# Two pairs of key-maximum scores issued beside feed-forward items 14 and 15; lead of 8 parts in place of 12; first projection beside the seventh pair

### What does this kernel compute?

```python
x = x + ffn(layernorm(x))               # 2 experts, D_FF = 512, relu
...
q = (x @ Wq.T).reshape(b, t, 8, 32)     # x here is layernorm(x)
k = ((x @ Wkv_down.T) @ Wk_up.T).reshape(b, t, 8, 32)
v = ((x @ Wkv_down.T) @ Wv_up.T).reshape(b, t, 8, 32)
scores = einsum('bqhd,bkhd->bhqk', q, k) * 32 ** -0.5
attn = softmax(scores)                  # subtracts the maximum of each query over 2048 keys
x = x + einsum('bhqk,bkhd->bqhd', attn, v).reshape(b, t, 256) @ Wo.T
```

### Which lines change?

The first two pairs of parts go to items 14 and 15 of the feed-forward layer on TensorE and VectorE. LEAD goes from 12 to 8, so that there are 36 pairs in place of 38 and 440 single parts in the steps in place of 436. The 19 projections stand at pairs 7 to 34 in place of 4 to 36. The slots behind the 16th keep their distance from the first pair after the items.

```diff
-    LEAD = 12
+    LEAD = 8
...
+        EARLY = (14, 15)
+
+        def slot_behind(m):
+            n = m - len(EARLY)
+            return ITEMS + n // 2 if n >= 0 and n % 2 == 0 and ITEMS + n // 2 < SLOTS else None
...
-        N_AUX, AUX_FROM = len(AUX) + KB // 2, 4
+        N_AUX, AUX_FROM = len(AUX) + KB // 2, 7
...
             for m in range(WIDE):
-                if m % 2 == 0 and ITEMS + m // 2 < SLOTS:
-                    behind(ITEMS + m // 2)
+                if slot_behind(m) is not None:
+                    behind(slot_behind(m))
...
+            for i in range(ITEMS):
...
+                if i in EARLY:
+                    maximum(EARLY.index(i))
+                behind(i)
+            add_result(NB - 1)
...
-            for m in range(WIDE):
+            for m in range(len(EARLY), WIDE):
                 maximum(m)
...
+            def first_reduces(m):
+                c, col, j = part_of_maximum(first_part(m))
+                if m == 0:
+                    pe.wait_ge(s_rl, 2 * ITEMS)
+                    pe.wait_ge(s_stack[FIRST_QUERIES], 16 * 8)
+                    pe.wait_ge(s_lows[FIRST_QUERIES], 16 * 4)
...
+                reduces(m)
+
+            for i in range(ITEMS):
+                if i + 2 < ITEMS:
+                    hidden(i + 2)
+                down(i)
+                if i in TURNED2:
+                    turn_second(TURNED2.index(i) + 1)
+                if i in EARLY:
+                    first_reduces(EARLY.index(i))
+                behind(i)
...
-            pe.wait_ge(s_rl, 2 * ITEMS)
-            for m in range(WIDE):
...
+            for m in range(len(EARLY), WIDE):
+                first_reduces(m)
+                if slot_behind(m) is not None:
+                    behind(slot_behind(m))
                 a = aux_after(m)
```

More of the change, by code:

```diff
@@ L795, in behind @@
                     low_first(FIRST_QUERIES)
[L797 to L812, removed]
             def maximum(m):
@@ L852, in split @@
                 dve.sem_inc(s_maxed, 1)
+            for i in range(ITEMS):
+                for b in blocks_at(i, SUMMED):
+                    add_result(b)
+                if i + 1 < ITEMS:
+                    combine(i + 1)
+                if i in HALVED2:
+                    b = HALVED2.index(i) + 1
+                    low_half(1, b, TURN2[b])
+                if i in (0, 1):
+                    add_first(i + 2)
+                if i in (1, 2):
+                    variance(1, i + 1, i + 2)
+                if i in (2, 3):
+                    scale(1, i, i + 1)
+                if i in EARLY:
+                    maximum(EARLY.index(i))
+                behind(i)
+            add_result(NB - 1)
             def sum_block(u, n):
@@ L1068, in behind @@
                     first(FIRST_QUERIES)
[L1070 to L1076, removed]
             def turn(c):
@@ L1104, in reduces @@
                     turn(turned_after(m))
+            def first_reduces(m):
[4 more added lines that the diff above has]
+                    pe.wait_ge(s_lows[FIRST_QUERIES], 16 * 4)
+                if c == 0 and col == 0:
+                    pe.wait_ge(s_stack[FIRST_KEYS[j]], 16 * 8)
+                    pe.wait_ge(s_lows[FIRST_KEYS[j]], 16 * 4)
+                if m == PARTS // 2:
+                    pe.wait_ge(s_stack[OTHERS], 16 * 6)
+                    pe.wait_ge(s_lows[OTHERS], 16 * 6)
+                reduces(m)
[8 more added lines that the diff above has]
+                behind(i)
             def beside(a):
```

### What did one profiled run look like?

The page is one execution under the profiler, slowest core; times in us unless marked ns, Lnnn a source line. Parts: engine busy times, 40 slices in busy tenths (PEclk is TensorE's granted clock), DMA queues, the critical chain, the costliest instruction groups (busy, mean ns, idle before and its releaser), DMA issues.

```text
span 545.0 us, 16206 instructions
## 1 busy us (share of the span) xinstructions
PE 516.6 (95%) x6826; PEld 269.1 (49%) x6826; DVE 433.8 (80%) x783; ACT 365.5 (67%) x700; POOL 400.1 (73%) x197
## 2 busy tenths in 40 slices
PE   7889987879999999999999999999999999989997
PEld 7656642343444554554455345445545535334665
DVE  5567688999888878888887888888888872998753
ACT  4566634538777767777776777777677767886453
POOL 3105439905999999999999999999999999750110
PEclk9999999999999999999999999999999999999999
DMA  7000213740000022004001300400130040040011
GB/s 194 3 0 2 52 42 95 186 92 2 4 2 4 3 9 17 3 3 23 5 2 6 21 4 3 22 4 3 9 19 3 3 23 3 2 21 1 2 40 38
DMA packets 20794, 13.23 MB, mean 24 GB/s; under 512 B 10002, under 2 KB 18450, under 8 KB 20722
## 3 DMA queue, kind: packets, MB, share of 16 engines
q1 hardware_dynamic: 17826, 8.53, 12.6%
q0 software_dynamic: 1504, 2.82, 2.2%
q10 hardware_dynamic: 1392, 0.85, 0.6%
HBM read 2.59 MB, written 1.05 MB: 7 GB/s over the span
## 4 chain that ended last, share of the span: by engine, by line
PE 68%; DVE 17%; ACT 4%; DMA 4%; SPq 3%; issue 2%; POOL 1%; ACTq 0%; DVEq 0%
PE ps L1087 31%; PE ps L1180 17%; DVE mpart L824 5%; DVE mpart L822 5%; PE ps L998 5%; PE ps L1197 4%; PE ps L1014 4%; PE ps L1201 3%; PE ps L1216 1%; SPq L344 1%; DMA orec<-orow 1%; PE ps L1023 1%; DMA orow<-rsum 1%; DVE stats L648 1%; ACT prob L587 1%
## 5 line engine op out<-in xcount | busy, mean ns | idle before, releaser
L824 DVE TENSOR_REDUCE mpart<-ps 128x1 f32<-128x512 f32 (+1 forms) x442 | 277.5, 691 | 47.2 <-PE ps L1087 39.5
L587 ACT ACTIVATE prob<-ps 128x512 f32<-128x512 f32 x512 | 266.8, 608 | 55.5 <-PE ps L1087 54.5
L453 POOL TENSOR_TENSOR bsum<-bsum,prob 128x1696 f32<-128x1696 f32 x56 | 213.4, 3811 | 8.0
L1087 PE MATMUL ps<-Qs,Ks 98*32 98x512 f16 x2048 | 178.6, 379 | 0.5 <-ACT V L574 0.2
L1087 PE MATMUL ps<-Ks,Qs 96*32 96x512 f16 x1744 | 158.6, 379 | 1.7 <-DVE mpart L824 1.0
L1180 PE MATMUL ps<-prob,V 128*32 128x512 f32 x1024 | 134.2, 592 | 1.0 <-ACT wide L592 0.6
L449 POOL TENSOR_TENSOR bsum<-prob 128x1696 f32<-128x1696 f32 x28 | 106.7, 3812 | 19.0 <-ACT prob L587 19.0
L1087 PEld LDWEIGHTS ps<-Qs,Ks 98*32 98x32 f16 x2048 | 61.1, 96 | 63.2 <-ACT prob L587 33.6
L409 POOL TENSOR_SCALAR wide<-x,rstd,shift 128x128 f32<-128x128 f32 x40 | 32.1, 812 | 81.4 <-DVE shift L685 81.4
L1087 PEld LDWEIGHTS ps<-Ks,Qs 96*32 96x32 f16 x1744 | 51.3, 95 | 72.8 <-DVE mpart L824 31.9
L1180 PEld LDWEIGHTS ps<-prob,V 128*32 128x32 f32 x1024 | 33.9, 110 | 25.7 <-issue 2.6
(11 more groups left out here) (121 smaller groups left out, 392.5 us busy)
## 6 DMA issues: line engine op xcount, KB each, us to landing
rcol<-osum SPq DMA_DIRECT2D x112, 2.0 KB, 1.8
orec<-orow SPq DMA_DIRECT2D x28, 64.0 KB, 5.7
x<-x_in SPq DMA_DIRECT2D x4, 256.0 KB, 5.5
Ks<-prob SPq DMA_DIRECT2D x32, 32.0 KB, 1.9
Ks<-prob POOLq DMA_DIRECT2D x6, 128.0 KB, 4.4
Ks<-prob SPq DMA_DIRECT2D x6, 128.0 KB, 4.4
Qs<-prob SPq DMA_DIRECT2D x6, 128.0 KB, 4.8
Qs<-prob POOLq DMA_DIRECT2D x6, 128.0 KB, 4.3
```

Source lines behind the costliest of these rows:

```text
L453: gp.tensor_tensor(total, total, gp_part(prob[:, s0 + n, :]), ALU.add).then_inc(s_add, 1)
L587: act.activation(prob[:, step % NP, j * BK:(j + 1) * BK], ps[:, ring_of_score(e), :], ACT.Exp, scale=SCALE).then_inc(s_p, 1)
L824: dve.reduce_max(mpart[:, col, j:j + 1], src.rearrange("p a b -> p (a b)"), axis=AX).then_inc(s_maxed, 1)
L1087: last = mm(ps[j * HD:(j + 1) * HD, bank, :], rows[:, j * HD:(j + 1) * HD], columns, start=True, stop=True)
```

### What were the times without the change?

| | before |
|---|---|
| median of 3 runs | 548.48 us (547.05 to 548.54) |
| profiled execution, its own time | 546.83 us |
| its span in the profile | 545.0 us |
| TensorE busy | 516.6 us (95%) |
| VectorE busy | 433.8 us (80%) |
| ScalarE busy | 365.5 us (67%) |
| GpSimd busy | 400.1 us (73%) |
| chain that ended last, by engine | PE 68%, DVE 17%, ACT 4%, DMA 4% |

### What was expected?

The prediction took VectorE's maxima to bound the lead and TensorE, busy 95%, the steps. Gains of 1.8 us (0.7 and 1.1) less 1.1 paid (0.6 and 0.5) took 0.7 off 548.48: 547.8 us, range 545.0 to 551.5.

### Did it help?

Change in run time: -0.44%.

| | before | after |
|---|---|---|
| median | 547.29 us (5 runs, 546.98 to 548.54) | 544.73 us (5 runs, 544.50 to 546.62) |
| ratio of the times | | 0.9956, 95% interval 0.9942 to 0.9969 |
| profiled execution, its own time | 546.83 us | 546.62 us |
| its span, mean granted clock of TensorE | 545.0 us, 0.999 | 544.6 us, 0.994 |
| the other four runs' mean clock | | 0.996 to 0.997 |

The change makes the kernel 0.44% faster by the ratio, 2.4 us of 547.3 (the two medians lie 2.6 us apart). The profiled execution of after is its slowest run, and the one with the lowest clock, so its trace shows only 0.4 us of that gain.

A forecast was written before the change was run, and what follows sets the result against it.

The forecast's parts named there:

- the likeliest case: Whole kernel: a time within 0.3% of the one before, given a chance of 0.52.
- the end of the lead: Split of chunk 0's maxima to first exponential: two pairs fewer shorten this 4.9 us stretch by 1.1 us.
- the four parts: Four single parts moved into the steps, where TensorE is the bound: at most 1.2 us, taken as 0.6 us.
- the later transposition: Chunk boundaries: next maxima's transposition one step nearer its use; slack 3.3 us falls to 0.7, stalls 0.5 us in all.
- The rival: Slack fails: TensorE waits 0.8 us at each of seven boundaries, about 553 us; slower by over 0.3% had chance 0.21.
- the early pairs: Before the feed-forward layer's last sum: two maxima of 1.23 us fill VectorE's 0.97 us idle, gaining about 0.7 us.

### Why was the prediction wrong?

The forecast was 547.8 us, in a range from 545.0 to 551.5; it took a time within 0.3% of the one before for the likeliest case. Measured were 544.73 us, 0.44% less than before. About 1.2 us of the distance to the forecast is the starting point: it was 548.48 us from three runs, and 547.29 us with two more. Of the 1.9 us that remain, two terms of the sum make up about 1.4: the end of the lead (0.8) and the four parts (0.6).

- **What the end of the lead gives.** The prediction took 1.1 us for having two pairs fewer between the split of chunk 0's maxima (into the two halves that the DMAs carry to the queries) and the first exponential. It is 1.92 us: 4.88 us before, 2.96 after. Before, the last projection stood beside one of those pairs, so its copy ended 3.6 us behind the split and the table load of 1.28 us behind that. After the change the copy ended 1.66 us behind the split, and the DMA of the maxima, which landed about 2.3 us behind it, let the scores go. The prediction had this DMA (0.6 and 1.7 us) but did not carry the sum through: with the 0.5 us from the first score to the first exponential it leaves 2.8 us of the 4.9, a gain of 2.1. So the step that failed here is a size, 1.1 us in place of 1.92. This is the main cause of the result: the lead of 8 parts alone, with one projection set back to its old pair, took 545.21 us against 547.23, which is 0.35% (0.21 to 0.48%), where the whole change gives 0.44%.
- **What four more parts in the steps cost.** The prediction took 0.6 us, from TensorE being busy 95% of the span. The step that failed is that a busy TensorE bounds the steps to their end; the term was about nothing. From the first exponential to the end of the span the changed kernel took 421.7 us and the one before, with four parts fewer there, 421.9. With the last four parts of the kernel before computed twice, 0.87 us more for TensorE, it took 547.33 us against 547.23 (an interval of 0.4 us less to 0.9 us more). Near the end of these steps VectorE's next layer norm waits for GpSimd's last addition: the mean of 128x8, whose like take 0.16 us, took 1.48 us. By the Trainium skill, SBUF — State Buffer, section "SBUF: two separate sides", VectorE and GpSimd share a port pair under an exclusive lock, which a VectorE operation with two inputs in SBUF needs and which the one that comes first holds for the whole instruction. The traces agree: the mean is such an operation, and it ended at 463.87 with GpSimd's addition at 463.84; in all eight traces it ended 0.02 to 0.04 us behind that addition.
- **What the later transposition costs.** The prediction gave 0.7 us of slack and half a microsecond of stall in all. At the first boundary the slack was gone (one DMA took 1.49 us to issue in place of 0.59), but only a weight load waited there, 0.53 us, and over the seven boundaries weight loads waited twice, 1.0 us in all (once, 0.6 us, before the change), and matmuls never. The rival, 0.8 us at each of seven boundaries and about 553 us, did not come; it lay above the stated range. The loss of slack was seen rightly; whether it costs the half microsecond or less, these waits do not tell.
- **What the early pairs give.** The prediction took 0.7 us. Together with the later projections, and with the old lead, they measured a ratio of 0.9989 (0.9973 to 1.0005), 0.6 us that the interval does not tell from nothing. But the later projections without them took 549.0 us, and with them 546.36: beside later projections the early pairs are worth 2.6 us. What they give with the projections at their old place no run shows. Within the lead most of their start is lost again: the ninth maximum began at 84.61 us with them and at 86.01 before, and the thirty-fifth at 118.14 and 118.40.
- **What was not foreseen: TensorE's clock.** Starting the projections at pair 7 leaves TensorE less busy just before 82 us, and its granted clock then fell to half. Projections from pair 7 on, alone, made the kernel before slower by 0.31% (0.12 to 0.49%), with the first of them three pairs later behind the feed-forward items, where in the change it is one pair later. In the profiled run of the change the fall lasted to 89 us and cost about 2.0 us, read from the same kernel with eight more matmuls, whose results nobody reads and with which the clock stayed up; where it was over by 86 us, in the kernel with the early pairs and the old lead, it cost nothing that the maxima show. By the Trainium skill, TensorE: Matmul & The Clock Gate, section "Terms", the penalty of a low clock is about its duration times one minus the clock ratio. By that rule the fall of some 7 us would have cost an estimated 3.5 us. The runs differ from it: 2.0 us for the long one and none for the short one. That VectorE set the pace for part of the time would explain it; no run tests this by itself.

The two parts that were timed, the lead of 8 with the fifth projection at its old pair (0.9965) and the early pairs with the later projections (0.9989), multiply to 0.9954; the whole change measured 0.9956. The shorter lead also gives nearly as much on top of the other part as by itself: 546.36 us with the old lead, 544.73 with the lead of 8. What stays open is why the clock falls in one kernel and not in another: it also fell, from about 85 us, in the kernel with the lead of 8 alone and the fifth projection one pair early, where TensorE had been busy 3.3 us of the 4 before 82, about as much as in the kernel before (3.37), where it did not fall.

### What carries over to other kernels?

Where a stage starts behind a chain (here split, DMA, copy and table load), look at which link of the chain is queued behind work that the stage does not need. Here the last copy was queued behind pairs of the next chunk, and with two pairs fewer, 2.46 us of VectorE, the kernel gained 1.9 us. A share of 95% does not make an engine the bound at the place where work is added: look at what the next stage's first operation waits for. When a count changes, see where an evenly spaced schedule puts each item: the lead of 8 alone took 547.64 us with its fifth projection one pair early and 545.21 us with it at its old pair, a difference that the clock can share. And parts of a change need not add: the early pairs were worth 2.6 us beside later projections, and the two together 0.6 us, which is not clear of noise.

### What did the runs show of the hardware?

- The granted clock of TensorE went to 0.5 for some microseconds in the middle of a kernel that used it at 0.999 on average. With the projections three pairs later the mean clock was low in all ten runs (0.991 to 0.994). In the lead the loss depended on the length: about 2.0 us for 82 to 89 us, none that shows for a fall that was over by 86 us. Of 25 runs of the kernel before the 16 with a mean clock of 0.999 or 1.0 took 546.9 us in the median, and the nine with 0.996 or 0.997 took 548.45; where in the kernel their clock fell no trace shows.
- A VectorE operation of 128x8 with two inputs in SBUF, whose like take 0.16 us, took 0.30 to 1.48 us in eight kernels beside an addition of GpSimd that takes 3.8 us, and ended 0.02 to 0.04 us behind it in each.
- The broadcast DMA of the reciprocals near the end took 7.43 us from the end of its issue to its landing in the traces of before and after, and 8.91 us in that of the kernel with the added matmuls. It stands on the chain that ended last in these three, and so a gain made earlier can be lost there.
